# One square sum for four pairs of heads: the squares as moving operand, a turn behind it, and a new order of work on the engines

### What does this kernel compute?

```python
def tanh_norm(t):
    n = jnp.linalg.norm(t, axis=-1, keepdims=True)     # over the 64 values of a head
    return jnp.tanh(n) * (t / jnp.maximum(n, EPS))
...
q, k, v = (l2norm(q), l2norm(k), l2norm(v))
sim = jnp.einsum('bhid,bhjd->bhij', q, k)
attn = jnp.square(jax.nn.relu(sim))
out = jnp.einsum('bhij,bhjd->bhid', attn, v)           # 16 heads, 257 x 64 each
out = tanh_norm(out)
b, h, n, d = out.shape
out = out.transpose(0, 2, 1, 3).reshape(b, n, h * d)
return out @ Wout
...
logits = t @ gate_w                                    # then top 2 of 8 experts
```

### Which lines change?

The squares of each pair are kept (8 buffers instead of 2). Four pairs at a time, `head_sums` runs four matmuls, each with a 128x32 indicator as stationary and the pair's 128x256 squares as moving operand, into four 32-row strips of one bank. ScalarE copies that bank to SBUF (`sums_out`), and `turn_sums` turns it with two matmuls of the old form (128x128 stationary, 128x8 moving). VectorE then copies 128x16 sums at a time, twice a sample instead of eight times. A pair's bank is now free for the next outputs when ScalarE has squared it.

The order of calls moves too: the mixer's matmuls are cut into three, with the second half's sums of the sample before between them; `turn_tokens` comes ahead of the last output projection; `sim(i, 5)` comes ahead of three projections; `query_sums` comes ahead of the last `attend`; on GpSimd the roots of the values' norms come ahead of the class row's work. Four buffers share space with others. In the later stages, `plan` is no longer a stage: its VectorE work stands ahead of the lower parts of the experts' weights in `load_experts`, and its stores behind the first four weight loads.

```diff
-                square_sums(i, 0)
...
-            def square_sums(i, p):
-                pe.wait_ge(o_sq, PAIRS * i + p + 1)
-                for t in range(LT):
-                    last = pe.matmul(ps[:, 2 + p % 2, SUMS + 2 * t:SUMS + 2 * t + 2], osq[:, p % 2, t * P:(t + 1) * P],
-                                     v.half2[:], start=True, stop=True, skip_group_check=True)
+            def head_sums(i, b):
+
+                pe.wait_ge(o_sq, PAIRS * i + 4 * b + 4)
+                if b == 0:
+                    need(pe, oT_done, 4 * i)
+                for g in range(4):
+                    last = pe.matmul(ps[32 * g:32 * g + 32, SBANK[b], 0:L], v.half2[:], osq[:, 4 * b + g, :], start=True,
+                                     stop=True, skip_group_check=True)
+                last.then_inc(o_sums, 1)
+
+            def turn_sums(i, b):
+                pe.wait_ge(sums_copied, 2 * i + b + 1)
+                for t in range(LT):
+                    last = pe.matmul(ps[:, SBANK[b], SUMS + 8 * t:SUMS + 8 * t + 8], osums[:, t * P:(t + 1) * P], v.sel8[:],
+                                     start=True, stop=True, skip_group_check=True)
                 last.then_inc(o_ss, 1)
...
-                need(pe, ss_done, PAIRS * i + p - 1)
+                need(pe, o_sq, PAIRS * i + p - 1)
                 pe.wait_ge(prob_done, PAIRS * i + p + 1)
...
+            def sums_out(i, b):
+                act.wait_ge(o_sums, 2 * i + b + 1)
+                act.activation(osums[:], ps[:, SBANK[b], 0:L], ACT.Copy).then_inc(sums_copied, 1)
...
-                if before:
-                    square_sums(i - 1, 7)
-                if more:
-                    mixer_inputs(j)
+                if more:
+                    mixer_queries(j)
+                if before:
+                    head_sums(i - 1, 1)
+                if more:
+                    mixer_keys(j, 0)
+                if before:
+                    turn_sums(i - 1, 1)
+                if more:
+                    mixer_keys(j, 1)
...
+                head_sums(i, 0)
+                if more:
+                    turn_tokens(j)
                 if before:
                     project_outputs(i - 1, 3)
-                if more:
-                    turn_tokens(j)
+                turn_sums(i, 0)
+                if more:
                     project_keys(j)
...
                 attend(i, d, 6)
-                square_sums(i, 5)
+                if more:
+                    query_sums(j)
                 attend(i, d, 7)
-                square_sums(i, 6)
-                if more:
-                    query_sums(j)
...
         load_experts(nc, v, a)
-        plan(nc, v)
         experts(nc, v, out)
```

More of the change, by code:

```diff
@@ L206, in _ @@
             pool.wait_ge(tables, 14)
+            pool.tensor_copy(v.sel8[:].rearrange("p (g h) -> p g h", h=2),
+                             v.ident[:].rearrange("p (g r) -> p g r", r=32)[:, :, 0:2])
             pool.tensor_copy(v.ident_bf[:], v.ident[:]).then_inc(identr, 1)
@@ L401, in mixer_and_attention @@
         kl = sbuf(nc, ctx, "kl", [P, KT, L], F32R)
+        eq, den, yT, ln = (b[:].bitcast(F32) for b in (kh, kl, qh, ql))
         qs = sbuf(nc, ctx, "qs", [P, PAIRS, L], F32R)
@@ L423, in mixer_and_attention @@
         oTs = sbuf(nc, ctx, "oTs", [P, 2, PAIRS, QCOLS])
-        osq = sbuf(nc, ctx, "osq", [P, 2, L])
+        osq = sbuf(nc, ctx, "osq", [P, PAIRS, L])
+        osums = sbuf(nc, ctx, "osums", [P, L])
         ssb = sbuf(nc, ctx, "ssb", [P, 2, LT, HEADS])
@@ L450, in mixer_and_attention @@
             nc, ctx, "sim_done", "relu_done", "prob_done", "av_done", "o_copied", "o_sq", "o_ss", "ss_done", "cleared")
-        kl_done, ql_done, parts_out, moved0, moved1 = sems(nc, ctx, "kl_done", "ql_done", "parts_out", "moved0", "moved1")
+        kl_done, ql_done, parts_out, moved0, moved1, o_sums, sums_copied = sems(
+            nc, ctx, "kl_done", "ql_done", "parts_out", "moved0", "moved1", "o_sums", "sums_copied")
         (o_low, o_lift, o_rooted, o_norms, o_tanh, o_scale, sc_turned, sc_hi, sc_split, sc_spread, oT_done, out_done,
@@ L460, in mixer_and_attention @@
         VPIECES = ((0, 0, 4), (0, 1, 5), (1, 0, 7), (1, 1, 4))
-        CLS, KN, QN, SUMS = 256, 320, 352, 264
+        CLS, KN, QN, SUMS = 256, 320, 352, 256
+        SBANK = (7, 4)
         def need(eng, sem, n):
@@ L563, in class_parts, with value_roots, value_rows @@
                 pool.wait_ge(p_ready, j + 1)
-            def value_rows(j, e, t):
+            def value_roots(j, t):
                 pool.wait_ge(v_lift, 2 * j + t + 1)
                 power(pool, vrn[:, t], vsm[:, t], v.inv_root).then_inc(v_rn, 1)
+            def value_rows(j, e, t):
                 pool.wait_ge(v_rn, 2 * j + t + 1)
@@ L577, in front @@
                 norm_roots(j)
+                value_roots(j, 0)
                 class_parts(j, e)
                 value_rows(j, e, 0)
+                value_roots(j, 1)
                 value_rows(j, e, 1)
@@ L592, in sample @@
                 if more:
+                    value_roots(i + 1, 0)
                     class_parts(i + 1, 1 - d)
                     value_rows(i + 1, 1 - d, 0)
+                    value_roots(i + 1, 1)
                     value_rows(i + 1, 1 - d, 1)
@@ L672, in sample @@
                 relu(i, 0)
+                if before:
+                    sums_out(i - 1, 1)
                 if more:
@@ L686, in sample @@
                 take_outputs(i, d, 4)
+                sums_out(i, 0)
                 if more:
@@ L704, in last @@
                 take_outputs(i, d, 7)
+                sums_out(i, 1)
                 norm_tanh(i)
@@ L755, in first_stats, with first_scaled @@
                 layer_norm_stats(j, mixed, stats, mv, rstd, ln_stats)
+            def first_scaled(j):
                 for t in range(LT):
@@ L821, in prob, with keep_sums @@
                 dve.tensor_tensor(PR[:, p % 2, :, :, 0:L], R[:, p % 2], R[:, p % 2], ALU.mult).then_inc(prob_done, 1)
[L823 to L826, removed]
+            def keep_sums(i, d, b):
+                dve.wait_ge(o_ss, 2 * i + b + 1)
+                dve.tensor_copy(ssb[:, d, :, 8 * b:8 * b + 8],
+                                ps[:, SBANK[b], SUMS:SUMS + 16].rearrange("p (t h) -> p t h", t=LT)).then_inc(ss_done, 1)
             def output_norms(i, d):
-                dve.wait_ge(ss_done, PAIRS * i + PAIRS)
+                dve.wait_ge(ss_done, 2 * i + 2)
                 dve.wait_ge(q_inv, i + 1)
@@ L878, in front @@
                 first_stats(j)
+                first_scaled(j)
                 tokens(j + 1)
@@ L897, in sample @@
                 if before:
-                    keep_sums(i - 1, 1 - d, 7)
+                    keep_sums(i - 1, 1 - d, 1)
                     output_norms(i - 1, 1 - d)
@@ L915, in sample @@
                 prob(i, d, 3)
-                keep_sums(i, d, 1)
                 if more:
@@ L920, in sample @@
                     scale_outputs(i - 1, 1 - d, 0)
+                if more:
+                    first_scaled(j)
+                if before:
                     scale_outputs(i - 1, 1 - d, 1)
-                keep_sums(i, d, 2)
                 if more:
@@ L935, in sample @@
                     result(i - 1)
+                keep_sums(i, d, 0)
                 if more:
@@ L954, in sample @@
                     value_lift(j, 1)
-                keep_sums(i, d, 6)
-                if more:
                     query_norms(j, e)
             def last(i, d):
-                keep_sums(i, d, 7)
+                keep_sums(i, d, 1)
                 output_norms(i, d)
@@ L977, in _, with mixer_queries @@
         def _(pe):
-            def mixer_inputs(j):
+            def mixer_queries(j):
                 pe.wait_ge(x2_ready, j + 1)
@@ L984, in mixer_inputs, with mixer_keys @@
                 last.then_inc(q_done, 1)
-                for t in range(LT):
[L986 to L991, removed]
+            def mixer_keys(j, t):
+                pe.matmul(ps[:, BK0 + t, :], v.ones_bf[0:96, :], v.biasr[0:96, 0:512], start=True, stop=False,
+                          skip_group_check=True)
+                for hp in range(2):
+                    last = pe.matmul(ps[:, BK0 + t, hp * 256:hp * 256 + 256], x2[:, hp, t * P:(t + 1) * P],
+                                     v.wkv_bd[:], start=False, stop=True, skip_group_check=True)
+                last.then_inc(kv_done, 1)
             def mix(j, bank, kv, done):
@@ L1006, in mix_values @@
                 pe.wait_ge(ev_done, LT * j + LT)
+                need(pe, ss_done, 2 * (j - 1))
                 mix(j, BNUM, 1, num_done)
@@ L1046, in project_queries @@
             def project_queries(j):
+                need(pe, ss_done, 2 * j - 1)
                 project(BQT, 0, qT_done)
@@ L1205, in sample @@
                 attend(i, d, 3)
-                square_sums(i, 2)
+                sim(i, 5)
                 if before:
@@ L1233, in sample @@
                 attend(i, d, 6)
```

(51 more changed lines are left out.)

15 lines of the change are left out of this document (1 added, 14 removed).

### Where does the old version spend its time?

How to read it: one execution, slowest core, us unless ns; L and a number is a source line. 1 busy time by engine, 2 the same in 40 slices (tenths; PEclk the granted TensorE clock), 3 DMA queues, 4 the chain that set the end, 5 groups by cost and what they waited for, 6 DMA issues and landing times. The chain is left out here.

```text
span 3643.9 us, 69402 instructions
## 1 busy us (share of the span) xinstructions
PE 3239.7 (89%) x23216; PEld 2461.1 (68%) x23217; DVE 2117.5 (58%) x5311; ACT 1405.0 (39%) x2820; POOL 1151.8 (32%) x1030
## 2 busy tenths in 40 slices
PE   4899999999999999999977999999999971999990
PEld 2677777777777777777645767777777751999990
DVE  4566656666566666566524666666666653444442
ACT  1443443443443443443412444444444432444440
POOL 2332433423424424424311222222222221444440
PEclk7899999999999999999968999999999995999995
DMA  2232322323323323323300111111111114444449
GB/s 73 76 83 56 78 78 52 86 66 63 86 60 70 86 61 68 86 61 69 81 8 27 34 37 42 44 44 39 36 41 44 41 36 148 77 76 77 76 77 291
DMA packets 219177, 249.00 MB, mean 68 GB/s; under 512 B 36129, under 2 KB 180834, under 8 KB 219122
## 3 DMA queue, kind: packets, MB, share of 16 engines
q1 hardware_dynamic: 184658, 204.82, 21.3%
q0 software_dynamic: 25936, 34.95, 5.8%
q10 hardware_dynamic: 8528, 8.52, 0.7%
HBM read 142.30 MB, written 105.87 MB: 68 GB/s over the span
## 5 line engine op out<-in xcount | busy, mean ns | idle before, releaser
L644 ACT ACTIVATE R<-psA 128x1024 f32<-128x1024 f32 x256 | 262.5, 1025 | 478.3 <-PE psA L1105 476.6
L821 DVE TENSOR_TENSOR PR<-R 128x1024 f32<-128x1024 f32 x256 | 313.6, 1225 | 0.0
L1120 PE MATMUL psA<-PR,V 128*64 128x258 f32 x2048 | 284.1, 398 | 0.0
L1820 DVE TENSOR_REDUCE m_nm<-psC 128x4 f32<-128x516 f32 (+1 forms) x256 | 239.0, 955 | 69.9 <-PE psC L2092 69.3
L1155 PE MATMUL psA<-wout,OT 128*128 128x256 f32 x1024 | 261.5, 400 | 15.5 <-DVE OT L863 15.5
L1691 ACT ACTIVATE m_PT<-psC 128x770 f32<-128x770 f32 x256 | 197.9, 800 | 185.0 <-PE psC L2121 185.0
L1155 PEld LDWEIGHTS psA<-wout,OT 128*128 128x128 f32 x1024 | 188.7, 194 | 48.7 <-DVE OT L863 18.4
L1608 POOL DMA_INDIRECT xg<-r_tn,r_idx x130 | 127.8, 983 | 279.5 <-DMA xg<-r_tn,r_idx 241.2
L1127 PEld LDWEIGHTS psA<-half,osq 128*128 128x128 f32 x1024 | 142.3, 201 | 94.0 <-issue 90.8
L66 POOL TENSOR_TENSOR rstd<-rstd,inv_root 128x2 f32<-128x2 f32 x64 | 45.6, 713 | 469.8 <-DVE rstd L721 469.8
L66 POOL TENSOR_TENSOR vrn<-vsm,inv_root 128x16 f32<-128x16 f32 x64 | 185.2, 2894 | 6.0 <-POOL pcl L561 5.0
(11 more groups left out here) (410 smaller groups left out, 8265.8 us busy)
## 6 DMA issues: line engine op xcount, KB each, us to landing
ks<-parts SPq DMA_DIRECT2D x512, 64.0 KB, 2.2
qs<-parts SPq DMA_DIRECT2D x512, 64.0 KB, 2.3
e_x<-xg SPq DMA_DIRECT2D x143, 129.0 KB
xraw<-in_x SPq DMA_DIRECT2D x66, 256.0 KB
xs<-m_zrow SPq DMA_DIRECT2D x32, 264.0 KB
f_even<-out_rows SPq DMA_DIRECT2D x13, 640.0 KB
f_odd<-xs SPq DMA_DIRECT2D x13, 640.0 KB
out_rows<-f_even ACTq DMA_DIRECT2D x13, 640.0 KB, 5.6
```

The lines of the kernel that those rows point to most:

```text
L644: act.activation(R[:, p % 2], ps[:, 0:2, :].rearrange("p a (t n) -> p a t n", t=LT), ACT.Relu).then_inc(relu_done, 1)
L821: dve.tensor_tensor(PR[:, p % 2, :, :, 0:L], R[:, p % 2], R[:, p % 2], ALU.mult).then_inc(prob_done, 1)
L1120: last = pe.matmul(ps[64 * hh:64 * hh + 64, 2 + p % 2, 0:QCOLS], V[:, d, t, n * DV:(n + 1) * DV], PR[:, p % 2, hh, t, :], start=False, sto ...
L1820: dve.tensor_reduce(nm[:, t, :, DK], ps[:, 0:4, cols], AX.X, ALU.max, negate=True).then_inc(max_done, 1)
```

### How fast was the old version?

| What | Before |
| --- | --- |
| median of three runs | 3639.7 us |
| time of the profiled execution | 3646.67 us |
| its span | 3643.9 us |
| TensorE matmul busy, whole span | 3239.7 us (89%) |
| VectorE / ScalarE busy, whole span | 2117.5 us (58%) / 1405.0 us (39%) |
| TensorE busy from 300 to 500 us | 194.41 of 200 us |
| mean granted TensorE clock, 300 to 500 us | 0.92 |
| granted clock, 928 to 932 us | 1.00 |
| granted clock, 936 to 940 us | 0.50 |
| granted clock, 944 to 948 us | 1.00 |

### What happened to the run time?

Faster: a run takes 3.5% less time than it did.

The changed kernel takes 3508.16 us (median of four runs, 3506.24 to 3508.53), the kernel before 3635.27 us (median of four, 3630.36 to 3646.9). The ratio is 0.9645, its 95% interval 0.9619 to 0.9671: 127 us faster. The profiled execution has a span of 3504.5 us against 3643.9 us before, 139.4 us less; the profiled execution of before, at 3646.67 us, was 11 us above its median. The runs of before spread over 16 us here, and over 37 us in later comparisons.

A forecast was written before the change was run, and what follows sets the result against it. TensorE was taken to bound the first attention, busy 97% of it. Sums 55 us, waits 20 and plan 11 made 86 us; 9 us for the clock was added, giving 3545 us, 8 times in 10 between 3490 and 3595 us.

The forecast's parts named there:

- TensorE bounds the loop: First attention: TensorE is busy 97% of it, VectorE and ScalarE have room, so work taken off TensorE's sequence saves time.
- The sums themselves: First attention: eight square sums a sample replaced by strips and turns, 3.7 us removed, 2.0 us added; 55 us in all.
- Waits taken away: First attention: waits for VectorE's copies of the sums (11.1 us) and for turned tokens (21.3 us); 20 us counted as gained.
- New waits: First attention: strips, ScalarE copy and turn, or early token turn, add about 2.5 us wait a sample; clock falls; 3670 us.
- The clock: Near a sample's end: with fewer matmuls of 2 to 16 columns, clock falls to 0.50 somewhat less often; 9 us.
- The merged plan: Plan stage, 3069.4 to 3081.9 us: its work now stands where VectorE waited for the first weights; 11 us gained.

The follow-up runs named there:

- the two waits alone removed: Kernel before with only the turn of the tokens moved ahead of the last output projection and the sixth pair's scores ahead of the first: 3584.1 us.
- those on VectorE and GpSimd: Kernel before with only value-norm roots moved ahead of class row's work and first values, and first layer norm's scaling behind one scaling of outputs: 3604.5 us.

### Why was the prediction right, and where it was not?

The forecast was 3545 us, 95 us less than before, with 3490 to 3595 us as its range; measured are 3508.2 us, 127 us less. The direction and the range held. The main cause of the outcome is not the one that the sum leaned on: **the new order of calls does most of it. With the old square sums kept, order and merged plan alone took 96 us off (3536.8 us); the new form of the sums alone took 41 us off (3591.9 us).** The intervals, 82 to 116 us and 27 to 60 us, are apart. By kind, of the 4.11 us by which a sample's period in the loop fell (55.25 us before, 51.14 us after), 1.9 us are the cheaper sums, 1.5 to 1.9 us the clock, and 0.1 us the net of the waits that went and the waits that came. That the time stayed in the range is in part luck: the waits and the plan brought some 23 us less than forecast, and the clock some 36 to 47 us more.

Point by point, per sample, by distances from start to start in the traces:

- **TensorE bounds the loop, so what comes off its sequence comes off the time: right in its first half.** It was busy 97% of the time before and is so after. But with the new sums alone its idle time rose from 1.63 to 3.54 us a sample, as much as the sums had saved; only the new order kept the saving (1.80 us in the changed kernel).
- **The sums themselves, forecast at 1.7 us a sample: right, a little small.** Eight square sums at 0.47 us are 3.76 us; two groups of four strips at 0.57 and two turns at 0.36 are 1.86 us. That is 1.90 us, 59 us over 31 samples. The Trainium skill, "TensorEngine Tiling (Array Packing)", "When to Use Tiling", names a factor of four for a stationary operand of 32 columns. The trace agrees to within a fifth: an output projection's float32 matmul of 256 columns takes 0.48 us (1.93 us for four), and four strips of 256 columns take 0.57 us.
- **Waits taken away, forecast at 20 us in all: mis-sized.** Two rows were read, 21.3 us for the turned tokens and 11.1 us for the copies of the sums, and of the 32 us only 20 were counted. The output projection's wait for VectorE, 15.1 us on another row (below), was not counted, and a wait costs more than its printed idle time. The three take 1.91 us a sample from start to start (0.80, 0.64 and 0.47), 59 us over 31 samples. Moving two calls of TensorE, and nothing else, removed the two larger ones and gave 58 us: some 41 us are the net of these waits, 9 us an output projection that overlaps better with what now follows it.
- **New waits: left out of the sum.** With less work on TensorE a sample's first scores come before the transfers of the queries: 2.34 us from the last `attend` to the scores where 1.02 is its cost. With two smaller waits around the third `attend`, 1.8 us a sample are given back, 56 us. So the net of old and new waits is some 3 us where 20 were forecast. New waits were named only as a way to a slower time. With half of those transfers left out the kernel took 3491.9 us, 16 us less, and TensorE waited as long some 5 us later, at the first `attend`, for GpSimd.
- **The clock, forecast at 9 us: the step that failed.** The prediction said that the granted clock should fall "somewhat less often". The time at 0.50 went from 190 to 71 us over 30 samples. What a us at 0.50 costs can be read inside the kernel before. Samples in which TensorE sat idle for the same 1.5 us took 53.7 us with 3.0 us at 0.50 and 56.3 us with 8.5 us: 0.47 us for each. Its 26 runs beside the experiments ran from 3620.1 us at a mean granted clock of 0.936 to 3657.5 us at 0.923, on a line (correlation -0.98) of 0.38 us more for each us at 0.50. The 119 us less are then 45 to 56 us, or 1.5 to 1.9 us a sample. This is an estimate; no run set the clock. The nearest is the kernel before with only the calls at the border of two samples moved: its idle time rose, its time at 0.50 fell by 47 us, and it took 17 us less.
- **The merged plan, forecast at 11 us: half.** TensorE's idle time ahead of the experts went from 79.5 to 74.0 us. The plan's eight stores moved in front of the fifth weight load on the same queue. I had looked at VectorE's idle time and not at the queue.

The row of the output projection before (count, busy us, mean ns, idle before and its releaser):

```profile
L1155 PE MATMUL psA<-wout,OT 128*128 128x256 f32 x992 | 252.0, 398 | 15.1 <-DVE OT L863 15.1
```

The timeline of the queue after, where the plan's stores now stand (start us, us, line, transfers):

```profile
2894.60 1.93 SPq L2324 DMA_DIRECT2D w_stage<-in_w  x4
2897.61 8.24 SPq L2330 DMA_DIRECT2D xg<-zeros  x8
2905.90 19.10 SPq L2324 DMA_DIRECT2D w_stage<-in_w  x12
```

The eight issues take 8.24 us, and ScalarE waits 6.5 us for the fifth block of weights, which cost it 0.74 us before. The stage of 12.5 us is gone, and the loading is some 7 us longer.

The sum nearly closes: 1.90 + 1.91 - 1.80 and 1.5 to 1.9 us for the clock are 3.5 to 3.9 us a sample, where the period fell by 4.11 us. About 0.28 us of the rest is the third output projection, 1.92 us from start to start with scores behind it and 1.64 us with an `attend` behind it. Over 30 periods the loop fell by 125.8 us, and what follows the last of them (the last sample, which has no next one woven into it, and the rest of the one before) by another 12 us.

How the parts share the clock: it fell less with the new sums alone (82 us at 0.50), with the new order alone (71 us), and hardly with the two waits alone removed (177 us). The two larger parts each bring nearly the whole of it, so this gain stands in both. That they add up to 137 us, only 10 us more than the whole, is within their noise, and the new order also covers waits that the new sums alone had made longer. Which single move does it in the order stays open: the moves at the border of samples left 143 us, those on VectorE and GpSimd 146 us.

### What carries over to other kernels?

Before a change that takes work off the busiest engine, list what ends next at each of its waits. Here the transfers of the queries and, behind them, GpSimd's values took back 1.3 us of a 4 us gain. Price a wait from start to start and not by its printed idle time, and look for a call that can be put between producer and consumer on the engine that waits, or that can go behind it on the one that is waited for: two moved calls gave 58 us, and the new form of the sums 41 us. When work goes into an earlier stage, read the queue that issues its transfers as well as the engine that computes it.

### What did the runs show of the hardware?

The granted clock falls at the same places again and again. Over the loop of the kernel before it falls 36 times, 27 of them around the border of two samples and 8 some 11 us ahead of it, behind the keys' sums of 8 columns and the products of 16. In the kernel before, the timeline of TensorE shows it (start us, us, line, records):

```profile
934.39 0.61 PE L1127 MATMUL psA<-half,osq 128*128 128x2 f32 x4
934.86 1.29 PE L1075 MATMUL psA<-ind,qsq 128*128 128x8 f32 x8
936.07 0.79 PE L1105 MATMUL psA<-qs,ks 64*128 64x256 f32 x4
936.80 1.01 PE L1127 MATMUL psA<-half,osq 128*128 128x2 f32 x4
937.67 2.05 PE L983 MATMUL psA<-x,wq_bd 128*128 128x256 f32 x4
939.52 0.63 PE L986 MATMUL psA<-biasr,ones_bf 96*128 96x512 bf16 x1
939.94 1.91 PE L989 MATMUL psA<-wkv_bd,x 128*128 128x256 f32 x4
```

The sums of 2 and 8 columns come first, then every group is stretched: scores 0.79 for 0.50 us, and a square sum 1.01 for 0.61 us. TensorE reads as busy all through; it is loading stationary operands for a few columns of work. In the changed kernel the clock falls 13 times, 12 of them while TensorE waits for the queries between the last `attend` and the scores:

```profile
916.03 1.09 PE L1137 MATMUL psA<-PR,V 128*64 128x258 f32 x8
918.37 0.80 PE L1122 MATMUL psA<-qs,ks 64*128 64x256 f32 x4 [1.24 <-DMA qs<-parts]
```

With half of the transfers left out, the wait moved to the first `attend`, and 12 of 13 falls come right behind it there. A wait is not needed, though: with two calls moved and only 0.40 us of idle time a sample the clock still fell 31 times.

The low clock comes in some samples and not in others, in the same kernel: before, periods of 53.7 to 56.3 us stand side by side. In the changed kernel 11 of 29 samples have 3.6 us of it or more, with periods of 51.4 to 52.8 us, and the others take 50.0 to 51.1 us. The same holds from run to run: the 26 runs of before spread over 37 us, and their times follow their mean granted clock (0.936 at 3620.1 us, 0.923 at 3657.5 us). The four of the changed kernel spread over 2 us, at 0.946 and 0.947.

The Trainium skill, "TensorE: Matmul & The Clock Gate", Part 1, says that a hardware block "sets K/N based on how busy the PE has been recently", K/N being the granted share of the clock. The traces agree as far as they go: nearly all falls stand behind small matmuls or in a wait. A busy share read from a profile doesn't show it coming, as TensorE read 97% busy in this loop. In the kernel before, the 190 us at 0.50 cost some 72 to 89 us of 3644 us, by the 0.38 to 0.47 us above.

A turn with 8 moving columns takes 0.36 us where an old square sum with 2 took 0.46 us, both two matmuls with a 128x128 stationary operand. The runs do not show why.
